# Layer 2 window attention with four landing banks, scores three units ahead and an earlier convolution; MLP input's low part in one instruction

**Profile.** One profiled execution on the slowest core, in us unless ns is written; L12 is line 12 of the kernel. 1 busy time (PEld: TensorE's weight loads), 2 busy tenths in 40 slices (PEclk: granted clock), 3 DMA queues, 4 the chain that ended last, 5 costly groups with the idle time before them and its releaser, 6 DMA issues. The chain is left out here.

```text
span 672.0 us, 15355 instructions; the slowest of 8 cores (663.6 to 672.0 us)
## 1 busy us (share of the span) xinstructions
PE 578.2 (86%) x5574; PEld 517.5 (77%) x5574; DVE 475.9 (71%) x663; ACT 368.5 (55%) x502; POOL 371.4 (55%) x226
## 2 busy tenths in 40 slices
PE   6868989999999999999999996976976666887566
PEld 5548978999999999999999995745763455565356
DVE  1867999999999998888888875464745553162544
ACT  3475566568755775667656742636647233353245
POOL 2139989999999999999999970002011121001120
PEclk9969999999999999999999997687999596777797
DMA  8100000000000000000000001900000000440000
GB/s 250 42 0 1 2 2 1 1 2 1 3 1 1 1 3 1 2 1 2 2 2 1 2 2 47 329 0 1 1 16 1 2 4 3 156 157 1 2 1 17
DMA packets 2521, 17.95 MB, mean 27 GB/s; under 512 B 784, under 2 KB 1168, under 8 KB 1936
## 3 DMA queue, kind: packets, MB, share of 16 engines
q1 hardware_dynamic: 2448, 16.97, 7.8%
HBM read 16.70 MB, written 0.26 MB: 25 GB/s over the span
## 5 line engine op out<-in xcount | busy, mean ns | idle before, releaser
L675 PE MATMUL l_banks<-l_vs,l_wgt_t 128*128 128x88 f32 x2304 | 345.8, 259 | 4.5 <-DVE l_picked L901 4.2
L675 PEld LDWEIGHTS l_banks<-l_vs,l_wgt_t 128*128 128x128 f32 x2304 | 343.5, 191 | 6.3 <-issue 6.2
L806 POOL TENSOR_TENSOR l_wgt<-l_hx,l_hy 128x1024 f32<-128x1024 f32 x144 | 310.3, 2174 | 21.5 <-PE l_banks L657 17.1
L657 PE MATMUL l_banks<-cst,l_wgt 128*128 128x128 f32 x1152 | 311.8, 273 | 1.9 <-POOL l_wgt L806 1.9
L750 ACT ACTIVATE l_wgt_t<-l_banks 128x1024 f32<-128x1024 f32 x144 | 147.5, 1025 | 121.7 <-PE l_banks L675 118.4
L657 PEld LDWEIGHTS l_banks<-cst,l_wgt 128*128 128x128 f32 x1152 | 202.7, 176 | 3.0 <-issue 3.0
L901 DVE TENSOR_TENSOR l_picked<-l_banks,l_pick 128x704 f32<-128x704 f32 x144 | 127.2, 884 | 33.5 <-PE l_banks L675 32.6
L907 DVE TENSOR_REDUCE l_core<-l_picked 128x8 f32<-128x792 f32 x128 | 123.4, 965 | 0.0
L873 DVE TENSOR_TENSOR l_hx<-l_om,cst 128x1152 f32<-128x1152 f32 x32 | 50.0, 1566 | 0.0
L732 ACT ACTIVATE l_hx<-l_hx 128x1152 f32<-128x1152 f32 x32 | 37.1, 1160 | 9.4 <-DVE l_hx L873 9.4
L737 ACT ACTIVATE l_hx<-l_hx 128x1152 f32<-128x1152 f32 x32 | 37.0, 1156 | 0.2
(11 more groups left out here) (328 smaller groups left out, 808.5 us busy)
## 6 DMA issues: line engine op xcount, KB each, us to landing
bands<-in_bands SPq DMA_DIRECT2D x1, 6144.0 KB, 22.5
conv<-in_conv SPq DMA_DIRECT2D x1, 4096.0 KB, 18.9
late<-in_late SPq DMA_DIRECT2D x1, 2496.0 KB, 15.0
conv<-in_conv SPq DMA_DIRECT2D x1, 1024.0 KB, 6.7
cst<-in_cst SPq DMA_DIRECT2D x1, 876.5 KB, 9.7
x<-in_x SPq DMA_DIRECT2D x2, 256.0 KB, 4.4
early<-in_early SPq DMA_DIRECT2D x1, 344.0 KB, 5.4
rows<-in_rows SPq DMA_DIRECT2D x1, 344.0 KB, 7.0
```

The costliest lines, as they stand in the source:

```text
L657: last = pe.transpose(flip[n % 2][:, p, :], wgt[:, n % 3, p].rearrange("t r x -> t (r x)"), const(cst, "ident"))
L675: last = pe.matmul(val[n % 2][:, p, 0:SC], wgt_t[:, n % 2, p, :], vs[:, g].rearrange("p c k -> p (c k)"), start=True, stop=True)
L806: pool.tensor_tensor(wgt[:, n % 3], hx[:, i % 2, u * UP:(u + 1) * UP, :].unsqueeze(2).broadcast_to([P, UP, STRIP, W]), hy[:, i % 2, u * UP ...
```

**Old kernel.**

- median of 3 runs: 672.1 us (671.85 to 674.85)
- profiled execution, its own time: 673.53 us
- its span, slowest core (core 2): 672.0 us
- spans of the 8 cores: 663.6 to 672.0 us
- TensorE busy: 578.2 us, 86%
- VectorE, ScalarE, GpSimd busy: 475.9, 368.5, 371.4 us

**Computes.**

```python
xw = windows of _ln(x)                       # 16 windows of 64 tokens, 128 channels, 8 heads
q, k, v = split(xw @ qkv_w.T + qkv_b)        # q scaled by 4
attn = softmax(q @ k.T + bias)               # per window and head, 64 x 64
out = attn @ v
img = v back as a 32 x 32 image
img = depthwise 9x9 convolution(img) + gaze_b
xf = x + (out + windows of img) @ proj_w.T + proj_b
h = _ln(xf) ; xf = xf + gelu(h @ fc1 + b1) @ fc2 + b2
```

**Patch.**

1. **Four landing banks.** The batches land in turn in the two banks of `work`, the bank of `flip` and the bank of `out_ps`. The first four batches wait for nothing; batch b then waits for batch b-4. The tenth batch, which holds only padding, is replaced by a memset of `turned` on GpSimd, and its 4 transposes and its copy on VectorE go away.
2. **Scores three units ahead.** Scores of unit 2 come before the convolution; in the loop over units `flips(u)` comes first and `scores(u + 3)` behind it. Masked keys for units 2 to 7 are all built by GpSimd ahead of its first normalisation.
3. **Convolution done by unit 4.** 8 groups run ahead of unit 0, then 5, 5, 5, 5 and 4 with units 0 to 4, each in one piece. `turn_conv` moves from unit 6 to unit 5, `project_conv` from unit 7 to unit 6. The sum of unit 0 and the exponential of unit 1 move up between the landing copies.
4. **MLP.** The copy `xn` and its instruction on ScalarE are gone; VectorE makes the low part as (scaled + bias) - high in one scalar_tensor_tensor.

```diff
-                    act.activation(xn[:, n, :], scaled[:, n, :], ACT.Identity, bias=column(vecs, b)).then_inc(shifted, 1)
...
-                    dve.wait_ge(shifted, n + 1)
-                    dve.tensor_tensor(xs[1][:, n, :], xn[:, n, :], xs[0][:, n, :], ALU.subtract).then_inc(x_low, 1)
+                    dve.scalar_tensor_tensor(xs[1][:, n, :], scaled[:, n, :], column(vecs, b), xs[0][:, n, :], ALU.add, ALU.subtract).then_inc(x_low, 1)
...
-    BATCHES = XI // JX
-    DONE = (0, 5, 11, 17, 23, 28, 32, 32, 32)
+    BATCHES = (PAD + W) // JX
+    DONE = (0, 8, 13, 18, 23, 28, 32)
...
+        landing = [work[:, 0], work[:, 1], flip.rearrange("p h m -> p (h m)"), out_ps.rearrange("p a n -> p (a n)")]
...
-                for u in range(UNITS):
-                    if u + EARLY_UNITS < UNITS:
-                        mask_pair(pool, kh, k, u + EARLY_UNITS, cst).then_inc(kh_ready, 1)
+                for u in range(EARLY_UNITS, UNITS):
+                    mask_pair(pool, kh, k, u, cst).then_inc(kh_ready, 1)
+                    if u == EARLY_UNITS:
+                        pool.memset(turned[:, :, BATCHES * JX:XI], 0.0).then_inc(edge_cleared, 1)
+                for u in range(UNITS):
                     normalize(u)
...
-                    if b >= 2:
-                        pe.wait_ge(turned_read[b % 2], b // 2)
+                    if b >= 4:
+                        pe.wait_ge(turned_read[b % 2], b // 2 - 1)
...
-                turn_columns(0)
-                turn_columns(1)
+                for b in range(4):
+                    turn_columns(b)
                 scores(0)
-                for b in range(2, BATCHES):
+                for b in range(4, BATCHES):
                     turn_columns(b)
                     if b == 5:
                         scores(1)
+                scores(2)
+                convolve(DONE[0], DONE[1])
                 for u in range(UNITS):
-                    mid = DONE[u] + (DONE[u + 1] - DONE[u]) // 2
-                    if u + 2 < UNITS:
-                        scores(u + 2)
-                    convolve(DONE[u], mid)
-                    if u == UNITS - 2:
+                    flips(u)
+                    if u + 3 < UNITS:
+                        scores(u + 3)
+                    if u + 2 < len(DONE):
+                        convolve(DONE[u + 1], DONE[u + 2])
+                    elif u == len(DONE) - 2:
                         turn_conv()
-                    flips(u)
-                    convolve(mid, DONE[u + 1])
-                    if u == UNITS - 1:
+                    elif u == len(DONE) - 1:
                         project_conv()
+                    else:
                         project_mixed(range(0, NW // 2))
                     values(u)
```

More of the change, by code:

```diff
@@ L331, in norm_mlp @@
         banks = ph.ps("banks", [P, 8, CH])
-        xn = ph.sb("xn", [P, count, size])
         scaled = ph.sb("scaled", [P, count, size])
@@ L340, in norm_mlp @@
         down = [banks[:, i, 0:size] for i in (7, 1)[0:count]]
-        names = ("shifted", "x_high", "x_low", "up_ready", "gelu_done", "hid_high", "hid_low", "down_ready", "added")
-        shifted, x_high, x_low, up_ready, gelu_done, hid_high, hid_low, down_ready, added = (ph.sem(s) for s in names)
+        names = ("x_high", "x_low", "up_ready", "gelu_done", "hid_high", "hid_low", "down_ready", "added")
+        x_high, x_low, up_ready, gelu_done, hid_high, hid_low, down_ready, added = (ph.sem(s) for s in names)
         with nc.Block() as block:
@@ L1331, in window_attention @@
         names = ("kh_ready", "value_ready", "vh_low", "vh_high", "score_ready", "biased", "max_ready", "less_max", "exp_ready", "sum_ready", "rsum_ready",
-                 "prob_ready", "flipped", "evacuated", "out_ready", "out_read", "turned_even", "turned_odd", "read_even", "read_odd",
+                 "prob_ready", "flipped", "evacuated", "out_ready", "out_read", "edge_cleared", "turned_even", "turned_odd", "read_even", "read_odd",
                  "conv_ready", "conv_read", "conv_flipped", "conv_t_low", "conv_t_high", "proj_ready", "added")
         (kh_ready, value_ready, vh_low, vh_high, score_ready, biased, max_ready, less_max, exp_ready, sum_ready, rsum_ready,
-         prob_ready, flipped, evacuated, out_ready, out_read, turned_even, turned_odd, read_even, read_odd,
+         prob_ready, flipped, evacuated, out_ready, out_read, edge_cleared, turned_even, turned_odd, read_even, read_odd,
          conv_ready, conv_read, conv_flipped, conv_t_low, conv_t_high, proj_ready, added) = (ph.sem(s) for s in names)
+        landing = [work[:, 0], work[:, 1], flip.rearrange("p h m -> p (h m)"), out_ps.rearrange("p a n -> p (a n)")]
         turned_ready, turned_read = (turned_even, turned_odd), (read_even, read_odd)
         def columns(b):
-            return turned[:, :, b * JX:(b + 1) * JX].rearrange("p c i -> p i c"), work[:, b % 2].rearrange("p (i c) -> p i c", c=C)
+            return turned[:, :, b * JX:(b + 1) * JX].rearrange("p c i -> p i c"), landing[b % 4].rearrange("p (i c) -> p i c", c=C)
         def half_of_values(b, e):
@@ L1384, in turn_columns @@
                 def turn_columns(b):
-                    if b >= 2:
-                        pe.wait_ge(turned_read[b % 2], b // 2)
+                    if b >= 4:
+                        pe.wait_ge(turned_read[b % 2], b // 2 - 1)
                     for i in range(JX):
                         at = b * JX + i
-                        last = pe.transpose(work[:, b % 2, i * C:(i + 1) * C], image[:, at:at + JX].rearrange("c j y -> c (j y)"), const(cst, "ident"))
+                        last = pe.transpose(landing[b % 4][:, i * C:(i + 1) * C], image[:, at:at + JX].rearrange("c j y -> c (j y)"), const(cst, "ident"))
                     last.then_inc(turned_ready[b % 2], 1)
@@ L1394, in convolve @@
                         pe.wait_ge(taps_loaded, 16)
-                        pe.wait_ge(read_even, BATCHES // 2)
+                        pe.wait_ge(read_even, (BATCHES + 1) // 2)
                         pe.wait_ge(read_odd, BATCHES // 2)
+                        pe.wait_ge(edge_cleared, 1)
                     for n in range(first, end):
@@ L1499, in _ @@
                         before_exp(1)
-                after_exp(0)
+                    elif b == 5:
+                        after_exp(0)
                 for u in range(1, UNITS):
@@ L1504, in _ @@
                     after_exp(u)
-                    if u == UNITS - 2:
+                    if u == len(DONE) - 1:
                         dve.wait_ge(conv_flipped, 1)
@@ L1546, in _ @@
                 exponentials(0)
-                for b in range(4, BATCHES, 2):
+                keep_columns(4)
+                exponentials(1)
+                for b in range(6, BATCHES, 2):
                     keep_columns(b)
-                exponentials(1)
                 for u in range(UNITS):
@@ L1554, in _ @@
                     keep(u)
-                    if u == 2:
+                    if u == 1:
                         keep_conv(0)
-                    elif u == UNITS - 3:
+                    elif u == len(DONE) - 3:
                         keep_conv(1)
-                    elif u == UNITS - 2:
+                    elif u == len(DONE) - 2:
                         act.wait_ge(conv_flipped, 1)
```

**Predicted.** Landing bound by TensorE and VectorE waiting in turn, then by loads of 256-instruction code blocks. 5.95 + 1.85 + 1.0 - 0 = 8.8, less 0.1 for hops: 8.7 saved, median 663.4 us, range 659.5 to 668.

**Outcome.** The edit saved 1.4% of the run time.

| | before | changed |
|---|---|---|
| median, 4 runs each on one chip | 672.3 us | 663.67 us (660.37 to 664.66) |
| ratio, 95% interval | | 0.9861 (0.9811 to 0.9910) |
| span of the slowest core, profiled | 672.0 (core 2) | 662.4 (core 4) |
| mean of the eight cores' spans | 668.5 | 656.5 |

The changed kernel is faster by 1.4%. Forecast were 663.4 and a range of 659.5 to 668. In the two profiles the cores' mean fell by 11.9 us, more than the slowest one's 9.6, so the near hit needs a look at its parts.

The account below looks back on a forecast made before the run.

Parts of the forecast that it names:

- Landing, 4.1 us: Landing with four banks: fewer waits for copies let the convolution start at 527.45, 4.1 us earlier.
- its signs: Landing: no TensorE idle time over 2 us except one of about 3 behind scores(0).
- Request ahead of execution: Convolution's start: the first code block is requested while TensorE stands at the convolution's waits, border at 529.55.
- the first block: First code block border inside the convolution: at 529.55 against 535.5, 5.95 us earlier, the landing's 4.1 included.
- rival 2: First block requested only when the convolution starts, there 3.8 us later: 1.7 lost, 665.1 us; 20 in 100.
- Six periods, 22.9 us: Convolution and units: six code-block periods stay paced by loads at 22.9 us, up to the border at 552.45.
- Fewer things behind the last border, 1.85: From the last border to `turn_conv`: less work remains, 2.95 us in place of 4.79, 1.85 saved.
- The end, 1.0: From `turn_conv` to the last projection: 11.35 us against 12.35, 1.0 saved.
- MLP, 0.1 lost: MLPs: 0.06 lost twice, 0.2 won in `l3m`'s wait for `xn`; together 0.1 lost to nothing.
- Rivals 1, 3, 4: Loads bind less, 657.7, 7 in 100; softmax tied to flips, 671.4, 7 in 100; slower clock, 675.5+, 4 in 100.

Follow-up runs that it names:

- e_pad: Changed kernel plus 24 long-satisfied semaphore waits on TensorE behind scores(0), moving the first block border ahead of the convolution; 666.31 us, ratio 0.9808 to before.
- e_small2: Changed kernel plus 64 small matmuls (256 instructions) in unit 0, spread over four output partition groups; profile only, mean span 660.9 us against 656.5.
- e_wide2: Changed kernel plus 2 wide matmuls (256 columns) in unit 0; ratio 0.9849 to before, mean span 657.4 us.
- e_order: Kernel before with only the order changed: scores three ahead, convolution done by unit 4, GpSimd's masks first; ratio 0.9892 to before.
- again: The changed kernel run once more on another chip, nothing altered; ratio 0.9814 to before.
- e_landing: Kernel before with only the landing changed: four banks, nine batches, memset of the edge; 667.81 us against 674.83, ratio 0.9887.
- e_mlp: Kernel before with only the MLP part changed: low part made in one VectorE instruction, no copy on ScalarE; ratio 0.9954 to before.
- v_first: Changed kernel with landing copies ahead of the softmax of units 0 and 1, two convolution steps ahead of scores(1); 657.73 us, ratio 0.9743 to before.
- v_fill2: v_first plus 20 filling matmuls of the convolution's form, four partition groups in turn, in TensorE's wait for the last copies; 654.42 us, ratio 0.9710 to before.
- e_small: Changed kernel plus 64 small matmuls (256 instructions) in unit 0, all into one group of 32 output partitions; ratio 0.9886 to before.
- v_fill: v_first plus 20 filling matmuls of the scores' form in TensorE's wait for the last copies; ratio 0.9804 to before.
- e_wide: Changed kernel plus 3 wide matmuls (256 columns, 12 instructions) in unit 0; ratio 0.9867 to before.

**Why the forecast held, and where its steps did not.**

- **Landing, 4.1 us.** Right in mechanism, short in size: 4.8 (mean of the cores). On core 4 the convolution starts at 526.85 where the forecast's 527.45 would be 527.68, counted from this core's start of the stage. The forecast has batch 5 and `scores(1)` at 1.06 and 0.73 us, their lengths at 1.2 GHz. Four cores ran them so and start the convolution at 15.1, against the forecast's 15.2; the other four ran them at 2.4 GHz (0.63 and 0.47 above) and start at 14.4. The 2.29 us ahead of the convolution follow from the forecast's times, but its signs allow no second wait of over 2 us; that sign was wrong.
- **Request ahead of execution.** This step failed. I took the first block to be asked for while TensorE stands at the convolution's waits, and gave the other case (rival 2) 20 in 100 and 1.7 us. The packet 0.8 us behind the first matmul shows rival 2's mechanism. The packet of 531.2 that I argued from belongs to a border at the end of `scores(2)`, ahead of the wait; it says nothing of a border behind one. Its price was lower than I made it: the block was there 3.26 us after the start, not 3.8, and the start was earlier than forecast, so the border came at 530.11, 0.33 late. That `e_pad`'s border, moved in front of the waits, gives 2.0 us back shows the cost.
- **Six periods, 22.9 us.** Right: 23.5 on core 4, and from the same border on the mean over the cores 22.5 (from 18.1 to 40.7 behind the stage's start). The forecast has a gap at every border; none stands near 533.6, and core 1 has none at its last border. `e_small2` and `e_wide2` show why nothing else mattered there. The Trainium skill, "Runtime: NRT & Kernel Launch", section "Instruction fetch mechanics", has the cost of a border mostly hidden; the trace disagrees in dense small matmuls, by gaps of up to 2.5 us at a border (core 0 of the changed kernel). With the landing this term gave 5.5, not 5.95.
- **Fewer things behind the last border, 1.85.** Right: 1.7 on the mean over the cores, 4.4 to 2.7 (2.1 on core 2, whose rows it was summed from), and 1.5 in `e_order`.
- **The end, 1.0.** The mis-sized term: 2.8 (means of `turn_conv` to last projection, 11.8 and 9.0). I moved each row at the duration it had before. Of the 1.8 more 1.0 is `project_conv`, 2.1 us in place of 3.2 on the mean, at the higher clock. Core 4 was at the low clock for about half of this stretch (granted clock 0.76), came to 10.56, nearer to my 11.35, and was the slowest core of the profile.
- **MLP, 0.1 lost.** This step failed too: 1.6 to 1.7 won. I read core 2, where the first low part does not wait for `xn`; in `l2m` that holds for six cores, and there the 0.06 lost is what came. Two cores, at the other clock level, have 0.63, and four have it in `l0m`.
- **Rivals 1, 3, 4.** None came: the gaps stayed, on core 4 no flip waits for GpSimd in the six periods, and the rest behind the stage became shorter.

Summed over the mean core: stage 10.0 in place of 8.8, MLP and the rest 1.7 in place of -0.1, and 0.2 from earlier stages, 11.9 in place of 8.7. What brought the time back to the forecast is that the metric is a maximum: the slowest core gained 9.6, the run 9.3 by its ratio. In `again` the ratio gives 12.5 (8.9 to 16.0), which is beyond the forecast's own range and nearer to what the marks say. Nor did the smaller share of the slowest core come again there: over the executions that its ratio counts the slowest core fell by 13.3 us (672.9 to 659.6) and the mean of the cores by 12.4. So the forecast's number was met partly by luck: terms that were too small (landing, end, MLP), one that was too large (the first block) and a slowest core that, on that chip, gained less than the mean.

Not settled: why TensorE had the high clock in the new tail. The runs tie it to the order (`e_order` has it on six cores, `e_landing` on none), but the order is neither needed (one core before, two of `e_mlp`) nor enough (four cores of `v_first` lack it), and no run shows a cause. Nor was the lag from crossing a border to its packet taken apart: 1.1 us in the median of the changed kernel, 0.8 to 1.7 there, 1.7 to 2.4 at the border inside the filling of `v_fill2`.

**What to carry to other kernels.**

Where a matmul costs 10 ns, count instructions as well as work: in this kernel the gap put down to "issue" that comes every 256 instructions is code. Wide work fits into it (1.1 us cost 0.2), while 256 small instructions more cost a whole period. Mind where the borders fall relative to a long wait; crossing one ahead of the wait cost nothing here. And read a wait on cores at both clock levels before calling it hidden. For a metric that takes the slowest core, a gain on seven of eight is only part of a gain.

**What was not expected of the hardware.**

- Small matmuls into one group of output partitions took several times as long as those that go round the four groups. Records of 32 columns in turn: 10 ns each at 2.4 GHz (131 in 1.30 us) and 15 at 1.2 GHz (131 in 1.99); into one group about 40 (126 in 4.91 to 5.24, `e_small`). Records of 128 columns from one group of rows into one group of 64 output partitions: 126 to 177 ns (40 in 5.05 to 7.09 us, `v_fill`); spread as the scores are, 29 ns (16 in 0.47).
- Semaphore waits that are long satisfied followed each other on TensorE every 0.11 us (24 from 510.1 to 512.6 in `e_pad`), the time of some ten of the convolution's records.
- A border with a gap follows the one before it after 2.9 to 4.6 us in dense small matmuls, mostly 3.2 to 4.3. Where TensorE had been late at the earlier border it is less: 2.0 to 2.7 us in `v_fill`, behind 1.95 of waiting for GpSimd and flips and scores at 1.2 GHz, and 3.0 to 3.5 in `e_wide`, behind the wide matmuls. In `v_fill` (core 4) the packet starts at 529.38, as early as TensorE comes to that border, where it otherwise follows by 1.1 us in the median. This fits a request that is made where instructions are handed to TensorE, ahead of the work that it still has queued; a border behind a semaphore wait was not requested during the wait.
